# Cross-attention with 16 narrow heads: value matmuls chained over four heads in every second step, in place of two heads in every step

**Trace summary.** One profiled execution on the slowest core, in us unless ns is written; L12 is line 12 of the kernel. 1 busy time (PEld: TensorE's weight loads), 2 busy tenths in 40 slices (PEclk: granted clock), 3 DMA queues, 4 the chain that ended last, 5 costly groups with the idle time before them and its releaser, 6 DMA issues.

```text
span 1821.5 us, 37878 instructions
## 1 busy us (share of the span) xinstructions
PE 1718.3 (94%) x11508; PEld 1383.0 (76%) x11508; DVE 1318.5 (72%) x2928; ACT 1123.2 (62%) x1955; POOL 599.2 (33%) x867
## 2 busy tenths in 40 slices
PE   5999999999999999975999999999998888989998
PEld 3667666666666666644888988889888888878987
DVE  6788888888888888866555565555657677687887
ACT  5777777777777777752555555555555555435553
POOL 4234444555444455433000000000001222587563
PEclk9999999999999999987999999999999999999999
DMA  5233333333333333233644445444445545699985
GB/s 191 76 111 117 117 127 120 105 126 115 113 120 124 121 107 124 93 134 122 225 149 139 161 130 169 147 141 161 128 156 180 174 166 196 226 311 301 306 289 176
DMA packets 213814, 286.53 MB, mean 157 GB/s; under 512 B 14205, under 2 KB 161661, under 8 KB 213757
## 3 DMA queue, kind: packets, MB, share of 16 engines
q1 hardware_dynamic: 193548, 244.38, 41.0%
q0 software_dynamic: 12288, 33.57, 5.5%
q10 hardware_dynamic: 7920, 7.87, 1.3%
HBM read 194.80 MB, written 90.96 MB: 157 GB/s over the span
## 4 chain that ended last, share of the span: by engine, by line
PE 42%; POOL 4%; issue 4%; ACT 1%; DMA 1%; DVE 1%; SPq 0%; DVEq 0%; ACTq 0%; POOLq 0%
PE y L1326 15%; PE gate L1306 13%; PE up L1306 13%; POOL picked L1234 3%; PE tp_e L1289 2%; ACT w_hi L1375 1%; POOL picked L1258 1%; POOL slot_rows L261 1%; DVE h_full L1494 0%; DMA slot_rows<-stages,idx_s 0%; ACT h_hi L1399 0%; DMA stages<-xn_rows 0%; DMA picked<-slot_rows,idx 0%; DVE res L1472 0%; DVE h_lo L1498 0%
## 5 line engine op out<-in xcount | busy, mean ns | idle before, releaser
L568 DVE TENSOR_REDUCE negm<-s_ps 128x2 f32<-128x512 f32 x512 | 328.6, 683 | 94.3 <-PE s_ps L804 92.0
L739 ACT ACTIVATE prob<-st_ps 128x512 f32<-128x512 f32 x512 | 281.0, 607 | 17.9 <-PE st_ps L814 16.4
L828 PE MATMUL pv<-prob,v_and_one 128*32 128x256 f32 x2048 | 270.7, 385 | 0.0
L1220 POOL TENSOR_TENSOR w_lo<-w_raw,w_hi 128x1024 fp32r<-128x1024 f32 x15 | 35.6, 2374 | 653.2 <-ACT w_hi L1375 653.2
L1326 PE MATMUL y<-w_hi,h_hi 128*128 128x256 f32 x824 | 237.9, 289 | 8.2 <-DVE h_lo L1498 8.2
L1399 ACT CAST h_hi<-h_full 128x512 fp32r<-128x512 f32 (+1 forms) x236 | 133.2, 564 | 177.8 <-DVE h_full L1494 177.7
L751 ACT CAST k_rows<-tp 64x512 fp32r<-64x512 f32 x256 | 148.8, 581 | 150.2 <-PE tp L793 147.1
L1326 PE MATMUL y<-w_lo,h_hi 128*128 128x256 f32 x824 | 236.9, 288 | 0.0
L1326 PE MATMUL y<-w_hi,h_lo 128*128 128x256 f32 x824 | 236.8, 287 | 0.0
L1393 ACT ACTIVATE act_g<-gate 128x512 f32<-128x512 f32 (+1 forms) x236 | 128.3, 544 | 160.0 <-PE up L1306 159.0
L1498 DVE TENSOR_TENSOR h_lo<-h_full,h_hi 128x512 fp32r<-128x512 f32 (+1 forms) x236 | 177.6, 752 | 65.4 <-ACT h_hi L1399 65.4
(11 more groups left out here) (195 smaller groups left out, 3635.9 us busy)
## 6 DMA issues: line engine op xcount, KB each, us to landing
w_raw<-in_L_ffn_ew SPq DMA_DIRECT2D x129, 512.0 KB, 4.4
w_raw<-in_L_ffn_sw SPq DMA_DIRECT2D x48, 512.0 KB, 6.1
slot_rows<-zeros SPq DMA_DIRECT2D x43, 512.0 KB, 3.1
c_in<-in_ctx SPq DMA_DIRECT2D x32, 512.0 KB, 3.5
rows<-slot_rows SPq DMA_DIRECT2D x28, 512.0 KB, 3.9
slot_rows<-y_out SPq DMA_DIRECT2D x28, 512.0 KB, 3.0
x_in<-in_x SPq DMA_DIRECT2D x32, 256.0 KB, 2.7
x_res<-in_x SPq DMA_DIRECT2D x32, 256.0 KB, 2.9
```

The source lines that it names most:

```text
L568: v.tensor_reduce(negm[:, j, mine], s_ps[:, a * HALF:(a + 1) * HALF].rearrange("p (h s) -> p h s", h=2), AX.X, ALU.max, negate=True).then_ ...
L739: a.activation(prob[:, s % 2, cols], st_ps[:, cols], ACT.Exp).then_inc(exp_done, 1)
L828: last = t.matmul(pv[at, h // R, :], v_cols[p][:, kt, h, :], prob[:, u % 2, c0:c0 + S], start=(kt == 0), stop=(kt == J - 1))
```

**Timings so far.**

- Runs: 1824.35, 1823.3 and 1821.08 us; median 1823.3 us
- Profiled execution: span 1821.5 us; the page gives no other time of it
- Attention, first score matmul to end: about 17 to 807 us of the span
- PE busy: 1718.3 us, 94%
- DVE, ACT, POOL busy: 1318.5 us (72%), 1123.2 us (62%), 599.2 us (33%)
- Matmuls of line 828: 2048 instructions, 270.7 us busy, 385 ns each
- Matmuls of line 814 and 804: 1024 in 177.9 us, 512 in 198.2 us
- Exponentials, line 739: 512, 281.0 us busy
- Row maxima, line 568: 512, 328.6 us busy

**Task.**

```python
Q = split_heads(layernorm(x)) * 16 ** -0.5     # 16 heads of 16 channels
K, V = split_heads(ctx[..., :256]), split_heads(ctx[..., 256:])
logits = einsum('bhqd,bhkd->bhqk', Q, K) + b    # and a mask by length
x = x + merge_heads(softmax(logits) @ V)
x = x + ffn(layernorm(x))                       # shared FFN and top 2 of 8 experts
```

**Change tried.**

`weigh` is called in even steps alone, for a group g of four heads (units 2g and 2g+1), and issues the first halves of the keys of all four heads, then the second halves. In step 0 it takes the last group of the batch before, in step s = 2, 4, 6 the group s/2 - 1. `prob` has four buffers in place of two. The semaphore `pv_done` counts groups (4 a batch) in place of units (8 a batch), and all who wait for it are counted anew.

```diff
-        prob = sb("prob", [P, 2, 2 * HALF])
+        prob = sb("prob", [P, 4, 2 * HALF])
...
-                    hold(pool, passed_pool, pv_done, U * b)
+                    hold(pool, passed_pool, pv_done, G * b)
...
-                        wait_for(act, pv_done, U * b + s - 1)
+                        wait_for(act, pv_done, G * b + s // 2 - 1)
...
-                            a.activation(prob[:, s % 2, cols], st_ps[:, cols], ACT.Exp).then_inc(exp_done, 1)
+                            a.activation(prob[:, s % 4, cols], st_ps[:, cols], ACT.Exp).then_inc(exp_done, 1)
...
-                        act.wait_ge(pv_done, U * b)
+                        act.wait_ge(pv_done, G * b)
...
-                        act.wait_ge(pv_done, U * b + 4)
+                        act.wait_ge(pv_done, G * b + 2)
...
-            def weigh(b, p, u):
-                pe.wait_ge(exp_done, 2 * (U * b + u + 1))
-                if u == 0:
+            def weigh(b, p, g):
+                pe.wait_ge(exp_done, 2 * (U * b + 2 * g + 2))
+                if g == 0:
                     pe.wait_ge(v_ready, b + 1)
-                if u % 4 == 0:
-                    wait_for(pe, oT_ready, 2 * (b - 1) + u // 4 + 1)
+                if g % 2 == 0:
+                    wait_for(pe, oT_ready, 2 * (b - 1) + g // 2 + 1)
                 for kt in range(J):
-                    for hh in range(2):
-                        h, c0 = 2 * u + hh, (hh * J + kt) * S
-                        at = slice(OW * (h % R), OW * (h % R) + OW)
-                        last = t.matmul(pv[at, h // R, :], v_cols[p][:, kt, h, :], prob[:, u % 2, c0:c0 + S],
+                    for r in range(R):
+                        h, u, c0 = R * g + r, 2 * g + r // 2, (r % 2 * J + kt) * S
+                        last = t.matmul(pv[OW * r:OW * (r + 1), g, :], v_cols[p][:, kt, h, :], prob[:, u % 4, c0:c0 + S],
                                         start=(kt == 0), stop=(kt == J - 1))
                 last.then_inc(pv_done, 1)
...
-                    wb, wp, wu = (b - 1, q, U - 1) if s == 0 else (b, p, s - 1)
-                    weighs = prev if s == 0 else cur
+                    wb, wp, wg = (b - 1, q, G - 1) if s == 0 else (b, p, s // 2 - 1)
+                    weighs = s % 2 == 0 and (prev if s == 0 else cur)
...
-                        weigh(wb, wp, wu)
+                        weigh(wb, wp, wg)
```

**Estimate beforehand.** PE was busy 94%, with ACT's chain nearly as long. Twelve batch pairs give 34.4 us, other batches 8.0, 0.5 and 2.8: 46 us won, 1777 us; own range 1759 to 1798, 8 in 10 1752 to 1806.

**After the run.** New time over old: 0.9847, so faster.

The changed kernel takes 1795.24 us, median of 4 runs (1794.15 to 1796.32), against 1823.82 us (1821.08 to 1827.16) for the kernel before on the same chip: a ratio of 0.9847, 95% interval 0.9833 to 0.9861. Its profiled execution spans 1794.5 us against 1821.5 us. That is faster, but by 27 to 29 us where 46 were forecast.

| us won, by the profiled spans | forecast | measured |
|---|---|---|
| batch 0 | 1.4 | 2.7 |
| batches 1 to 3, 5 and 30 | 8.0 | 6.6 |
| batch 4 | 0.5 | 0.6 |
| odd b, 7 to 29 (12) | 20.5 | 19.2 |
| place batches, 6 to 28 (12) | 13.9 | 0.7 |

A forecast was written before the change was run, and what follows sets the result against it.

The forecast's parts named there:

- A chain of 16 for 0.98 + 0.02 us: In `weigh`: four strips run side by side, so 16 matmuls cost what 8 did, 0.98 us, plus 0.02.
- Rival A: In `weigh`: strips run two heads at a time, 0.86 us more a chain; slower, 1864 us; chance 13%.
- ACT as what is late next: In batches with odd b: ACT's order limits the gain to 1.7 us, 24.11 becoming 22.4 us.
- the 0.94 us from an exponential to the next step: In ACT's chain: 1.58 us from exponential to PE's next `weigh`, less st's usual 0.64 us.
- Early batches: Batches 1 to 3, 5 and 30: 1.6 us won each, 8.0 us together.
- Batch 0: First batch, lacking parts of the steps: 1.4 us won, by estimate.
- Place batches: Even batches 6 to 28, where DVE has 22.75 us of work: 24.66 becomes 23.5 us, 1.16 won each.
- The lead: In place batches: unit 5's maxima start 1.3 us ahead of the batch's first st, where it was 0.67.
- POOL's keys move with the batch: POOL's keys of batch b+2, queued behind its copy of the values, shift along with the batch; no size given.
- Batch 31 and after: Last batch, lacking parts of the steps: 1.4 us won by estimate; FFN phase begins earlier, otherwise untouched.
- What would show it: In PE's timeline: 16-matmul chains of about 1.1 us, st waiting for `prob` in odd steps, busy time about 20 us.
- The rival of 5 to 25 us won: Half of a mishap where s waits for maxima or tq for `k_rows`, 0.5 us in steps 3 and 7; chance 6%.

The follow-up runs named there:

- the moves: Changed kernel with ACT's step-0 copy to `oT` ahead of the `k_rows` copies: 1789.41 us; with step 4's copy also moved into step 6: 1788.02 us.
- the wait was filled: Changed kernel with 26 transposes that nobody reads in step 0 of batch 31, where PE waits for ACT: 1792.8 us, ratio 0.9827.
- POOL's wait: Changed kernel with POOL's copy of the values and key operations held, with even b, until DVE's first reciprocal: 1797.98 us, ratio 0.9856.

**Why the prediction was right and wrong.**

- **A chain of 16 for 0.98 + 0.02 us:** right, 1.00 us. Rival A, two strips at a time, fell with the first four starts. The Trainium skill's rule that matmuls start strictly in program order ("TensorE: Matmul & The Clock Gate", Part 3: Packing small matmuls — row/col tiling) disagrees with this case's runs again: in either order of the heads four matmuls start together, and the chain lasts 1.07 to 1.08 us.
- **ACT as what is late next:** right in kind, shown by the moves; the sizes were off both ways. For odd b, means over the batches: steps 0 and 1 together won 0.0 (forecast 0), step 3 won 0.67 (0.49), steps 4 and 5 won 0.76 (1.01), step 6 gave back 0.27 (0.23), step 7 won 0.66 (0.48). Step 2 gave back 0.19 where 0.02 was forecast. In all 1.6 for 1.7, so errors cancelled. One of them is a misreading: the 0.94 us from an exponential to the next step had 0.64 us of st taken off, while in the row itself st starts 0.75 us after the exponential and lasts 0.83 (788.06, 788.81 and 789.64). So the step behind begins 0.19 us earlier than summed, and its st takes 0.19 us longer: what the odd steps won beyond the forecast, the even ones gave back.
- **Early batches:** 1.35 for 1.6. **Batch 0:** 2.7 for 1.4. Its step 1 fell from 3.28 to 2.27 us, where the walk for the others had nothing to win. It has no copy to `oT` in step 0, and 2.27 us is near the 2.30 of early batches with that copy moved; why step 1 had lasted 3.28 us before is not shown.
- **Place batches:** this step failed, 0.7 us for 13.9, and it is most of the difference. The prediction took DVE's list at the length that the trace of before showed and only started it earlier. The lead came as forecast, DVE's idle time ahead of the maxima did go, but the list grew by 1.17 us, since two of its operations (L574 and L221 in batch 20) now fell beside POOL's. With 1.17 us added, the forecast's 23.5 us become 24.67; measured were 24.63. "POOL's keys move with the batch" was true, and was taken for harmless: DVE moved within the batch, and so against POOL.
- **Batch 31 and after:** a loss of 2.9 us for a gain of 1.4. 2.6 us were lost in steps 1 and 2, and that is the clock's: it stayed up when the wait was filled. No term of the prediction stood for it. The estimate of 1.4 was too high without it, too: with the clock kept, batch 31 takes 18.13 us to its step 7, against 18.45 before.
- **What would show it:** PE's busy time was to fall to about 20 us and stayed at 21.87 of 22.50. Rows of s in odd steps, with no `weigh` ahead of them any more (477.35), take 1.10 us where they take 0.73 to 0.74 between full neighbours. The second of their two matmuls starts 0.60 us after the first and not 0.34, and the row counts as busy nearly throughout; so busy time does not show such slack. Nor did st wait for `prob` in odd steps of batch 19; the wait that showed is tq's for `k_rows`.
- **The range:** 1795 lies inside the forecast's own range, 1759 to 1798, near its slow end, for reasons that are not in it: that it lies inside is owed to the width of the range. The rival of 5 to 25 us won was close in size, but its mechanism (waits in steps 3 and 7) did not occur: those steps won more than forecast.

**What to carry to other kernels.**

When work goes from one engine, the others keep their lists but meet at other times: before taking a list's length over from the old trace, lay the engines that work on the same memory side by side at their new times. A small operation whose duration jumps and whose end is another engine's end is the row to look for. Freed time on TensorE that turns into waiting can cost clock; look at the granted clock of each stretch that gets slack.

**What the runs showed of the hardware.**

- DVE's operations with two inputs in SBUF grew longer beside POOL's large copies and subtractions: L221 from 0.15 to 1.27 us, L574 from 0.17 to 0.68, L629 from 0.68 to 1.29 and 1.76. Those that read PSUM did not (one L619 0.36 to 0.43 us with them and without). It goes the other way too: POOL's L482, which began 0.02 us after DVE's L223, took 0.53 us and 0.23 before.
- The Trainium skill says that DVE and GpSimd hold a pair of SBUF ports exclusively for a whole instruction, and counts DVE operations with two SBUF inputs among those that block ("SBUF — State Buffer", SBUF: two separate sides). These rows agree. L217, with a tensor and a column as inputs, took 0.67 us before and 0.23 after beside the same kind of POOL operation (an indirect store, L261); that is not explained here.
- TensorE's clock fell from 2.4 to 1.2 GHz after waits of 1.32 us (ahead of step 6 with POOL's wait) and of 2.22 and 0.84 us (batch 31), and one chain of 16 then cost 0.87 us more. Work that nobody reads, put into the wait, kept it up. The length of a wait alone does not decide it: the clock stayed at 1.00 in batch 20 of the changed kernel with waits of 1.22 and 1.08 us, and in batch 31 of the kernel before with one of 2.06 us.
